# An eight-sublayer network on eight cores: row-split scores, stages without barriers, filler matmuls, and causal attention in two passes

## The diff under test

1. `Block` gives way to `Stage`, which only appends an engine's program: no engine waits where a sublayer or a norm ends. Semaphores carry each dependency instead, and are cleared once, in causal attention. The loads at the start no longer stand in a Block of their own.
2. The norm takes its statistics in two halves; outputs of a sublayer lie in two PSUM banks, a pair of tiles in each.
3. `keep_busy` puts matmuls whose results nobody reads between TensorE's real ones, in the norms and at places of the attentions.
4. Scores of heads of 8 use 32 rows of the array, a row group for each of four heads; those of heads of 64 use 64 rows, two heads side by side. Queries and probabilities of the local layers are copied as 128 x 512 halves, no longer as 64 x 1024, and keys have a halo of 32 columns of the tile before.
5. Causal attention computes its scores twice: queries in rows, for the maxima; then keys in rows, with minus the maximum added by a bf16 matmul in three parts. Probabilities come out ready for the values; a minimum with a cap table takes out later keys after the exponential.
6. The token shift is one transpose and a copy shifted by a column; layer weights come in six pieces.

```diff
+class Stage:
+    def __init__(self, nc):
+        self.nc = nc
+    def vector(self, program):
+        program(self.nc.vector)
+    def scalar(self, program):
+        program(self.nc.scalar)
+    def tensor(self, program):
+        program(self.nc.tensor)
+    def gpsimd(self, program):
+        program(self.nc.gpsimd)
+    def sync(self, program):
+        program(self.nc.sync)
...
+def keep_busy(core, pe, columns, bank=0):
+    pe.matmul(core.ps[:, bank, 0:columns], core.ident[:], core.xnT[:, 0:columns], start=True, stop=True)
...
+    @block.vector
+    def _(dve):
+        x1, turn = core.x, t0
+        if result is None:
+            dve.wait_ge(core.x_loaded, 16)
+        else:
+            for pair in HALVES:
+                result.wait(dve, pair[-1])
+                row_statistics(core, dve, result.tile, pair, sems.var_ready)
+            if c0 > 1:
...
+        else:
+            keep_busy(core, pe, BANK, result.spare)
+            pe.wait_ge(sems.var_ready, t0 + 1)
+            keep_busy(core, pe, BANK, result.spare)
+            keep_busy(core, pe, BANK // 2, result.spare)
+            pe.wait_ge(sems.var_ready, t0 + 3)
+            keep_busy(core, pe, BANK, result.spare)
+        for t in range(TILES):
+            pe.wait_ge(sems.xn_ready, c0 * TILES + t + 1)
+            pe.transpose(core.ps[:, 4 + t // 2, (t % 2) * P:(t % 2 + 1) * P], core.xn[:, t], core.ident[:]).then_inc(sems.turned, 1)
...
-                        last = pe.matmul(ps[:, slot(u) + i, at:at + TOK - kt * P], kT[:, kt * P:(kt + 1) * P],
-                                         qz[:, j % 2, g, kt * P:TOK], start=True, stop=True)
+                        last = pe.matmul(ps[:, slot(u) + i, at:at + TOK - kt * P], kT[rows(g), kt * P:(kt + 1) * P],
+                                         qz[rows(g), j, kt * P:TOK], start=True, stop=True)
...
+                if t:
+                    keep_busy(core, pe, BANK, 4)
...
-                    last = pe.matmul(ps[:, SCORES + t // 2, t % 2 * 2 * P:(t % 2 + 1) * 2 * P], kT[:, p % 2, tile(t)], qz[:, p % 2, :, tile(t)],
-                                     start=True, stop=True)
+                    for h in range(2):
+                        last = pe.matmul(ps[:, SCORES + h, tile(t)], kT[own(h), p % 2, tile(t)], qT[own(h), p % 2, tile(t)], start=True, stop=True)
...
+                    if t:
+                        pe.matmul(outputs_ps(t // 2)[:, t % 2].rearrange("p h c -> p (h c)"), qT[:, p % 2, tile(t)], state[:, t, :],
+                                  start=True, stop=False, skip_group_check=True)
                     for h in range(2):
-                        dst = outputs_ps(t // 2)[:, t % 2, h]
-                        last = pe.matmul(dst, inner[:, t, h], vals[:, p % 2, t, h], start=True, stop=(t == 0))
-                        if t:
-                            last = pe.matmul(dst, qz[:, p % 2, h, tile(t)], state[:, t, h * VW:(h + 1) * VW], start=False, stop=True)
+                        last = pe.matmul(outputs_ps(t // 2)[:, t % 2, h], inner[:, h, t], vals[:, p % 2, t, h],
+                                         start=(t == 0 and h == 0), stop=True, skip_group_check=True)
...
+    QUERY_ROUNDS = [((3, 0),), ((2, 0), (0, 3 * P)), ((1, 0),)]
+    KEY_ROUNDS = [((0, 0),), ((1, 0),), ((2, 0), (3, 2 * P))]
+    KEY_WIDTH = [TOK, TOK - P, TOK - P]
+    R = len(KEY_ROUNDS)
+    ROUNDS = PER * R
+    SLOTS, RING = 3, 4
+    ORDER = [("max", n) for n in range(R + 1)] + [("turn", 0)]
+    for n in range(ROUNDS):
+        ORDER.append(("scores", n))
+        if n + R + 1 < ROUNDS:
+            ORDER.append(("max", n + R + 1))
+        if n % R == R - 1 and n + 1 < ROUNDS:
+            ORDER.append(("turn", n // R + 1))
...
-                    pe.matmul(ps[:, c, col:col + (t + 1) * P], qz[:, 2 * (pair % 2) + h, t * P:(t + 1) * P],
-                              kT[:, 0:(t + 1) * P], start=True, stop=False, skip_group_check=True)
-
-                    last = pe.matmul(ps[:, c, col + t * P:col + (t + 1) * P], ident16[:], later16[:], start=False, stop=True, skip_group_check=True)
-                last.then_inc(S.scores_ready, 1)
-
...
-                for k in range(TILES):
-                    last = pe.transpose(ps[:, 4 + i % 2, k * P:(k + 1) * P], pr[:, i % RING, k * P:(k + 1) * P], core.ident[:])
...
+            def mask_max_scores(n):
+                for a in range(2):
+                    slot_free(pe, ("max", n, a))
+                    for i in range(2):
+                        for s, (t, col) in enumerate(QUERY_ROUNDS[n % R]):
+                            at = col + t * P
+                            pe.matmul(ps[:, slot(("max", n, a)) + i, at:at + P], ident16[:], later16[:], start=(s == 0), stop=False, skip_group_check=True)
+            def max_scores(n):
+                j = n // R
+                queries_here(j)
+                for a in range(2):
+                    for t, col in QUERY_ROUNDS[n % R]:
+                        for i in range(2):
+                            g = rows(2 * a + i)
+                            last = pe.matmul(ps[:, slot(("max", n, a)) + i, col:col + (t + 1) * P], qz[g, j, t * P:(t + 1) * P], kT[g, 0:(t + 1) * P],
+                                             start=False, stop=True, skip_group_check=True)
+                    last.then_inc(S.max_scores_ready, 1)
+            def turn_top(j):
+                slot_free(pe, ("turn", j, 0))
+                pe.wait_ge(S.split, j + 1)
+                for t in range(TILES):
+                    last = pe.matmul(ps[:, slot(("turn", j, 0)), t * P:(t + 1) * P], top16[:, t].rearrange("p g c -> p (g c)"), ident16[:], start=True, stop=True)
+                last.then_inc(S.top_turned, 1)
+            def scores(n):
+                j = n // R
+                pe.wait_ge(S.topT_ready, j + 1)
+                for a in range(2):
+                    slot_free(pe, ("scores", n, a))
+                    for s, (kt, at) in enumerate(KEY_ROUNDS[n % R]):
+                        for i in range(2):
+                            g = rows(2 * a + i)
+                            pe.matmul(ps[:, slot(("scores", n, a)) + i, at:at + TOK - kt * P], kT[g, kt * P:(kt + 1) * P], qz[g, j, kt * P:TOK],
+                                      start=(s == 0), stop=False, skip_group_check=True)
+                        for i in range(2):
+                            g = rows(2 * a + i)
+                            last = pe.matmul(ps[:, slot(("scores", n, a)) + i, at:at + TOK - kt * P], first16[g], topT16[g, kt * P:TOK],
+                                             start=False, stop=True, skip_group_check=True)
+                    last.then_inc(S.scores_ready, 1)
...
+            for kind, n in ORDER:
+                if kind == "max":
+                    if n == 1:
+                        pe.wait_ge(S.v_ready, 1)
+                    mask_max_scores(n)
+                    if n == 0:
+                        pe.wait_ge(S.kT_ready, 1)
+                    max_scores(n)
+                elif kind == "turn":
+                    turn_top(n)
+                else:
+                    scores(n)
+                    if n >= 1:
+                        values(n - 1)
+                    if n >= R + 1 and n % R == 1:
+                        turn_outputs(n // R - 1)
...
+                act.activation(probs[:, u % RING, :, 0:width], ps[:, at:at + 2, 0:width], ACT.Exp).then_inc(S.exp_ready, 1)
...
+            def keep_earlier_keys(u):
+                dve.wait_ge(S.exp_ready, u + 1)
+                for _, at in KEY_ROUNDS[u // 2 % R]:
+                    mine = probs[:, u % RING, :, at:at + P]
+                    last = dve.tensor_tensor(mine, mine, cap[:].unsqueeze(1).broadcast_to([P, 2, P]), ALU.min)
+                last.then_inc(S.masked, 1)
...
-        qz = sb("qz", [P, 2, 2, PAIRS, P])
-        kT = sb("kT", [P, 2, PAIRS, P])
+        qT = sb("qT", [P, 2, PAIRS, P])
+        kT = sb("kT", [P, 2, PAIRS, WIN + P])
...
-            copy(qz[own_head(odd), n % 2, odd], ps[own_head(odd), 0:2, :].rearrange("p a (b c) -> p (a b) c", c=P)).then_inc(done, 1)
+            copy(qT[:, n % 2, 4 * high:4 * high + 4], ps[:, high, :].rearrange("p (b c) -> p b c", c=P)).then_inc(done, 1)
...
-            copy(prz[own_head(odd), odd], ps[own_head(odd), 4:6, :].rearrange("p a (b c) -> p (a b) c", c=P)).then_inc(done, 1)
+            copy(prT[:, 4 * high:4 * high + 4], ps[:, 4 + high, :].rearrange("p (b c) -> p b c", c=P)).then_inc(done, 1)
...
-                pe.matmul(ps[0:HALF, 0, 0:P], z[:, t, 0:HALF], core.ident[:], start=True, stop=True)
-                last = pe.matmul(ps[HALF:P, 0, 0:P], z[:, t, HALF:D], core.t.step[:], start=True, stop=(t == 0), skip_group_check=True)
-                if t:
-                    last = pe.matmul(ps[HALF:P, 0, 0:1], z[:, t - 1, HALF:D], core.t.carry[:, 0:1], start=False, stop=True, skip_group_check=True)
-                last.then_inc(S.x_turned, 1)
```

(125 more changed lines are left out.)

651 lines of the change are left out of this document (375 added, 276 removed).

## What the kernel has to compute

```python
# 0 differential attention: 2 x 8 heads of 8, RMS norm and rotary on q and k, causal
y = (softmax_causal(q1 @ k1.T * s) @ v - lam * softmax_causal(q2 @ k2.T * s) @ v) @ Wproj.T
# 1 silu(x @ wg.T) * (x @ wu.T) @ wd.T          (int8-like weights, hidden 384)
# 2 one-head attention, scores multiplied by a band of 64
# 3 shared expert plus weighted top-2 expert     (T = 512, 128 wide)
# 4 linear attention, 16 heads of 64, chunked running state, sigmoid gate
# 5 eight experts, 256 hidden, top 2 of a softmax router
# 6 causal softmax attention, 16 heads of 8
logits = einsum('bhsd,bhtd->bhst', q, k) / sqrt(8)
probs = softmax(where(tril, logits, neg_inf)); out = einsum('bhst,bhtd->bhsd', probs, v)
# 7 six layers of local attention (16 heads of 64, windows of 32, each with the window before) + FFN
for i in range(6):
    x = attn_layer(shift_tokens(x), ...) + x   # q, k: l2norm, scale, rotary; 32 queries x 64 keys a window
    x = ffn_layer(shift_tokens(x), ...) + x    # layernorm, a * gelu(gate), hidden 341
```

## Baseline

| | before |
|---|---|
| time, median of 3 (us) | 869.64 (865.92 to 888.33) |
| span of the profiled execution (us) | 868.2 |
| spans of the eight cores (us) | 855.9 to 868.2 |
| granted TensorE clock, mean of a die | 0.913 and 0.918 |
| TensorE matmul busy (us, share) | 699.6 (81%) |
| VectorE busy | 527.3 (61%) |
| ScalarE busy | 391.9 (45%) |
| GpSimd busy | 236.2 (27%) |

### Profiler output for the unedited kernel

One profiled execution on the slowest core, in us unless ns is written; L12 is line 12 of the kernel. 1 busy time (PEld: TensorE's weight loads), 2 busy tenths in 40 slices (PEclk: granted clock), 3 DMA queues, 4 the chain that ended last, 5 costly groups with the idle time before them and its releaser, 6 DMA issues. The chain is left out here.

```text
span 868.2 us, 20569 instructions; the slowest of 8 cores (855.9 to 868.2 us)
## 1 busy us (share of the span) xinstructions
PE 699.6 (81%) x8490; PEld 484.2 (56%) x8490; DVE 527.3 (61%) x1099; ACT 391.9 (45%) x686; POOL 236.2 (27%) x202
## 2 busy tenths in 40 slices
PE   4995572699968969994469899889898899999964
PEld 2453341488854636663236566666566666666653
DVE  4344335455535456675457778777688777777752
ACT  4442332434412225552334455555455555555532
POOL 4220101200001023200635435335444434543410
PEclk8897786799977989997588999999999999999996
DMA  7940000000000000000001302302221230210100
GB/s 216 328 154 0 0 1 0 1 1 1 2 0 1 1 0 1 1 2 0 1 19 26 102 20 82 101 20 64 63 77 27 74 100 14 81 26 19 25 21 9
DMA packets 9307, 36.53 MB, mean 42 GB/s; under 512 B 2048, under 2 KB 2560, under 8 KB 7296
## 3 DMA queue, kind: packets, MB, share of 16 engines
q1 hardware_dynamic: 9216, 35.23, 13.7%
HBM read 26.38 MB, written 0.20 MB: 31 GB/s over the span
## 5 line engine op out<-in xcount | busy, mean ns | idle before, releaser
L1490 POOL TENSOR_TENSOR lt_qb<-lt_qa,lt_qb 128x1024 f32<-128x1024 f32 x36 | 84.9, 2359 | 193.6 <-DVE lt_qb L1855 193.6
L1552 PE MATMUL ps<-w_layer,lt_xT 128*128 128x512 f32 x144 | 80.1, 672 | 3.9 <-ACT lt_xT L1724 3.8
L140 POOL TENSOR_SCALAR x<-x,shift 128x128 f32<-128x128 f32 x24 | 14.0, 603 | 252.7 <-DVE mv L89 252.7
L1495 POOL TENSOR_TENSOR lt_rot<-lt_qb,lt_rr 128x1024 f32<-128x1024 f32 x36 | 68.4, 1901 | 38.6 <-ACT lt_rr L228 34.4
L1835 DVE TENSOR_REDUCE lt_ss<-lt_sq 128x16 f32<-128x1024 f32 x36 | 43.9, 1220 | 39.9 <-ACT lt_sq L1731 39.4
L1731 ACT ACTIVATE lt_sq<-ps 128x1024 f32<-128x1024 f32 x36 | 36.9, 1025 | 65.5 <-PE ps L1552 65.5
L148 PE MATMUL ps<-tables,xn 128*128 128x128 f32 x28 | 9.0, 466 | 53.1 <-DVE xn L132 53.1
L1562 PE MATMUL ps<-tables,lt_rot 128*128 128x128 f32 x288 | 39.8, 283 | 11.5 <-POOL lt_rot L1495 10.5
L1562 PEld LDWEIGHTS ps<-tables,lt_rot 128*128 128x128 f32 x288 | 33.5, 146 | 27.3 <-POOL lt_rot L1495 23.9
L1602 PE MATMUL ps<-lt_kT,lt_qz 128*32 128x64 f32 (+1 forms) x2688 | 43.1, 216 | 5.9 <-issue 5.1
L1626 PE MATMUL ps<-lt_vals,lt_prz 128*32 128x64 f32 x2304 | 40.5, 221 | 9.0 <-issue 9.0
(11 more groups left out here) (281 smaller groups left out, 1605.5 us busy)
## 6 DMA issues: line engine op xcount, KB each, us to landing
w_layer<-in_layers SPq DMA_DIRECT2D x6, 1600.0 KB, 7.8
w_layer<-in_layers SPq DMA_DIRECT2D x6, 1152.0 KB, 5.7
lt_vals<-lt_vals SPq DMA_DIRECT2D x36, 128.0 KB, 2.4
lt_vals<-lt_vals SPq DMA_DIRECT2D x60, 64.0 KB, 2.5
w_sublayer<-in_weights SPq DMA_DIRECT2D x1, 3076.0 KB, 26.8
w_sublayer<-in_weights SPq DMA_DIRECT2D x1, 2560.0 KB, 18.0
tables<-in_tables SPq DMA_DIRECT2D x1, 1681.0 KB, 9.5
w_sublayer<-in_weights SPq DMA_DIRECT2D x1, 576.0 KB, 3.8
```

What stands on the lines that cost most here:

```text
L1490: pool.tensor_tensor(qb[:, c], qa[:, c], qb[:, c], ALU.add)
L1495: pool.tensor_tensor(rot[:, c].rearrange(heads, c=HD), qb[:, c].rearrange(heads, c=HD), rr[:, c].unsqueeze(2).broadcast_to([P, HEADS, HD]) ...
L1552: last = pe.matmul(ps[:, a, :], turned_input(n), weights(n).qkv[:, a * BANK:(a + 1) * BANK], start=True, stop=True)
```

## Measured

The kernel now needs 13.5% less time.

| | before | after |
|---|---|---|
| time, median of all runs (us) | 883.86 (865.92 to 920.65, 6 runs) | 758.85 (750.01 to 774.12, 6 runs) |
| ratio, with 95% interval | | 0.8648 (0.8602 to 0.8693) |

What follows compares the result with a forecast made beforehand. TensorE's order of work was taken to bound the local layers, latency the middle sublayers. Terms 45+6+14+17+13+32 = 127 us, of which 117 was kept, gave 752 us, 8 in 10 between 712 and 800.

Steps and rivals of the forecast that it cites:

- TensorE's order of work sets the pace of the local turn, about 21 us: Local layers, steady stretch: TensorE, busy 46.45 of 50 us, sets about 21 us a step; work leaving it shortens the step.
- Local scores and values, 83.6 us, fall to half; copies add a little: Local layers: 64-row operands side by side roughly halve 83.6 us; fewer token-shift matmuls and half-size copies add a little.
- The predicted 45 us for this stage: Local layers: 45 us off from halved scores and values, fewer token-shift matmuls and half-size copies.
- Differential scores fall to a quarter, 14 us off: Differential attention: scores of 40.1 us fall to about a quarter on TensorE; exponentials stand behind them, so 14 us off.
- Causal scores twice at a quarter each, 17 us off: Causal attention: scores, 44.1 us, computed twice at a quarter each; probability transposes and their copies go; 17 us off.
- Linear attention 13 us off: Linear attention: state products of 18.9 us halve and so do the scores; 13 us off.
- 6 us at the start of the local layers: Start of the local layers: 6 us off, besides the 45 us for that stage.
- Barriers, split statistics and a warmer array: 32 us: Stage closes and norms: VectorE's 22.8 us of waits on the path, closed norm blocks, split statistics, warmer array; 32 us off.
- The rival, about 900 us, with row groups one after the other and fillers ahead of real work: Whole kernel: serial row groups cost causal scores 44.1 us more, some sixty fillers delay real work; about 900 us; slower: 0.02.
- 10 us held back: Whole kernel: of the summed 127 us only 117 was kept, since gains in one queue uncover waits in another.

## Afterwards

### Why the prediction was right in its total, and where its steps missed

The time is 13.5% less for several causes, and the runs name these. The largest is the turn of the local layers' loop, which fell from 22.2 to 19.2 us on core 1 and from 21.9 to 19.2 on core 7: 50.7 and 45.5 us over 17 turns. It fell because VectorE and ScalarE copy queries and probabilities out of PSUM as 128 x 512 each in place of 64 x 1024 (with these copies alone put back the turn was 20.5 us and the ratio 0.8968 in place of 0.8648), and because of VectorE's order and the token shift (put back together: 20.2 us, 0.8886). Before the local layers the causes are the missing barriers (put back: 0.8964), the fillers (taken out: 0.8915) and the row groups of the differential scores (undone: 0.8846). These overlap and do not add exactly.

**TensorE's order of work sets the pace of the local turn, about 21 us.** This step failed. With the two row halves no longer at work together TensorE was busy 275.0 of 288 us in place of 269.0, and the turn stayed at 19.2 us. With TensorE's old order put back the turn was 19.4 us. The turn is a round trip through several queues. In ten of 13 turns of the changed kernel it took 19.3 us: 4.0 us through VectorE's queue, 1.2 through TensorE, 8.4 through ScalarE's queue and 5.6 through TensorE. In the other three, 20.1 to 20.4 us, the queue of TensorE or of VectorE stood in ScalarE's place. What is taken out of that ring shortens the turn, what is taken out beside it does not. The profile before pointed there: in a turn of 22.2 us TensorE was idle 2.3 us and VectorE 5.3.

**Local scores and values, 83.6 us, fall to half; copies add a little.** Both sizes missed, in opposite ways. Scores and values fell to 27.2 + 31.6 = 58.8 us. For the scores the runs show by what: 43.1 us before, 35.9 with halo keys (2304 instructions in place of 2688), 31.2 with 64 rows in place of 128, 27.2 with the halves side by side. In the turn, all 64-row operands were worth 0.3 us. The copies, called little, were worth 1.3 us a turn. The trace had it: 64 x 1024 cost VectorE 1228 ns before, and the 128 x 512 copies of other sublayers 684. The Trainium skill, "VectorE: DVE Perf Modes", section "Why `tensor_reduce` can't reduce along partition axis", says that each of the 128 lanes is a pipeline of its own; the trace agrees, since the same number of elements took 1228 ns on 64 partitions and 684 on 128. The predicted 45 us for this stage stand beside 45.5 to 50.7 measured, for other reasons than those given, and that is luck.

**Differential scores fall to a quarter, 14 us off.** They fell from 40.1 to 13.9 us, 2.9 times, and undoing it alone moved the next sublayer from 61.0 to 81.3 us: 20 us, since TensorE had set the pace there (busy 39.5 of 42 us with it undone). The Trainium skill, "TensorE: Matmul & The Clock Gate", section "Measured speedup vs the span model", gives 3.07 times for four row groups of 32 rows and 512 columns; this trace comes near it at 2.9.

**Causal scores twice at a quarter each, 17 us off.** This term was mis-sized by 11.5 us or more. With the old causal attention put back the stretch took 89.8 us in place of 84.3. The pass for the maxima cost 14.5 us and the one for the exponentials 23.0, with 9.8 more for the bf16 matmuls that add the maxima: 47.3 us (groups overlap) against 44.1 for the one pass of before. What went was 24.2 us of transposes, and the stretch, with less work on TensorE, ran at clock 0.92 in place of 0.98.

**Linear attention 13 us off.** 14.5 us measured on core 1 and 11.8 on core 7, shares of barriers and fillers included, so the term by itself was smaller; state products went from 18.9 to 10.6 us. No run isolates it.

**6 us at the start of the local layers.** The stretch up to the end of the first step fell from 70.9 to 60.6 us, 10.3, of which the longer turns, fillers and memsets have shares that no run isolates.

**Barriers, split statistics and a warmer array: 32 us.** Probably too small. Barriers alone cost 21.4 us when put back ahead of the local layers, close to the 22.8 us that VectorE had waited for the close of stages. Taking the fillers out cost 13 us there and 19 in all. In the three short sublayers the granted clock, a mean of the two levels 1.2 and 2.4 GHz as a share of the higher, was 0.95 with fillers and 0.75 without, with TensorE otherwise at the same work; that stretch took 54.9 and 61.3 us. The Trainium skill, "TensorE: Matmul & The Clock Gate", section "What's actually happening", says that the gate follows how busy the array has lately been; the trace agrees. Split statistics were not tried alone.

**The rival, about 900 us, with row groups one after the other and fillers ahead of real work.** It fell on both counts: groups did overlap, 40.1 us to 13.9, and the fillers gave more than they took.

So the total held by luck in part. A causal term 11.5 us or more too large and 10 us held back stood against differential scores 6 us, the start of the local layers 4 us, and barriers with fillers 2 us or more too small, while the local turns came out at their size by another mechanism.

### What to carry to other kernels

When no engine is full in a pipelined loop, find the ring: follow the chain of waits for several turns, since it can change its way, and count what each engine puts into it; here 0.4 us a turn of TensorE's busy time beside it bought nothing. Divide a copy between two engines by elements a partition (128 x 512 each), not by partitions (64 x 1024 each). In short stages bound by latency, a filler matmul placed where TensorE waits anyway can pay through the granted clock; measure by taking it out.

### What the runs showed of the hardware that was not expected

- Neighbouring small matmuls on different row halves gained only 13 and 12% of busy time (31.2 to 27.2 us, 35.9 to 31.6) over the same matmuls ordered half by half; the second half of the rows came nowhere near halving it. For each score instruction of 64 columns: 15.6 ns with 128 rows, 13.5 with 64 rows in turn, 11.8 side by side.
- The same number of 32-row score matmuls took 14.5 us in one pass of causal attention and 23.0 us in the other, where bf16 matmuls on the same row groups and waits stand between. What of that is the mixing and what the waits was not tried.
- Causal attention ran at a granted clock of 0.98 with 82.52 us of TensorE's busy time and at 0.92 with 69.46. That making a short stage lighter for TensorE lowers its clock is the reading here; no run tried it apart.
- ScalarE changes its activation tables twice a turn, 1283 ns each time, and in eight of 13 turns both loads stand in the ring in full: 2.6 of 19.3 us that the change left as they were.
